# The end of a two-layer attention kernel: which engine adds which exponentials of the last two blocks

## The diff under test

In block 14 quads 6 and 7 are added by DMAs that GpSimd starts, quad 7 only after VectorE has added quad 5 to the same buffer. The folds and the join of block 14 stay with VectorE, but stand behind the scaling of pair 6 and the last block's quad 2. In the last block VectorE adds quad 5 as well, and TensorE sums quads 6, 7 and VectorE's total: three sums where there were four. `end_step` is the semaphore that counts the steps of the end.

```diff
-        LAST_QUADS = {31: 5}
@@ wait_quad_summed
             if g == LAST:
-                engine.wait_ge(end_step, 10)
-            elif g == LAST - 1 and k >= 3:
-                engine.wait_ge(end_step, 1 if k < 5 else k - 1)
+                engine.wait_ge(end_step, 5)
+            elif g == LAST - 1 and 3 <= k <= 5:
+                engine.wait_ge(end_step, 1 if k < 5 else 4)
             elif k in quad_in:
                 engine.wait_ge(quad_in[k], 16 * (g + 1))
@@ GpSimd, add_quad
                 if k < 6:
                     pool.wait_ge(two_added[b], g + 1)
+                elif (g, k) == (LAST - 1, 7):
+                    pool.wait_ge(end_step, 4)
                 else:
@@ GpSimd, behind its loop
+            add_quad(LAST - 1, 6)
+            add_quad(LAST - 1, 7)
@@ TensorE, last block
-                if t in LAST_QUADS:
-                    k = LAST_QUADS[t]
-                    pe.wait_ge(exp_done, MT * LAST + 4 * (k + 1))
-                    last_denominator(k - 5, quad(LAST, k), 3)
             weighted_sum(LAST, 6)
             pe.wait_ge(exp_done, MT * LAST + 28)
-            last_denominator(1, quad(LAST, 6), 3)
+            last_denominator(0, quad(LAST, 6), 2)
             pe.wait_ge(exp_done, MT * BLOCKS)
-            last_denominator(2, quad(LAST, 7), 3)
-            pe.wait_ge(end_step, 13)
-            last_denominator(3, quad_sum(LAST, 0), 3)
+            last_denominator(1, quad(LAST, 7), 2)
+            pe.wait_ge(end_step, 12)
+            last_denominator(2, quad_sum(LAST, 0), 2)
@@ VectorE
             def fold_late(g, b, step):
 
-                if (g, b) == (LAST - 2, 1):
-                    dve.wait_ge(quad_in[7], 16 * (g + 1))
-                if (g, b) == (LAST - 1, 0):
-                    dve.wait_ge(quad_in[2], 16 * (g + 1))
+                dve.wait_ge(quad_in[6 + b], 16 * (g + 1))
                 dve.wait_ge(end_step, step - 1)
@@ VectorE, the order of the end
             join_late(LAST - 2, 3)
-            add_late_quad(5)
-            add_late_quad(6)
+            add_late_quad()
             sum_z(LAST - 2)
             invert(CHUNKS - 2)
-            add_late_quad(7)
-            fold_late(LAST - 1, 0, 7)
-            fold_late(LAST - 1, 1, 8)
-            join_late(LAST - 1, 9)
             add_last_quad(1)
             scale(CHUNKS - 2)
             add_x1(CHUNKS - 2)
             add_last_quad(2)
-            sum_z(LAST - 1)
+            fold_late(LAST - 1, 0, 7)
+            fold_late(LAST - 1, 1, 8)
+            join_late(LAST - 1, 9)
             add_last_quad(3)
             add_last_quad(4)
+            sum_z(LAST - 1)
+            add_last_quad(5)
             copy_last_denominator()
```

More of the change, by code:

```diff
@@ L1339, in add_two_late, with add_late_quad @@
                 nc.vector.tensor_tensor(quad_sum(g, 1)[:], quad(g, 3), quad(g, 4), ALU.add).then_inc(end_step, 1)
-            def add_late_quad(k):
+            def add_late_quad():
                 g = LAST - 1
-                dve.wait_ge(end_step, 3 if k == 5 else k - 2)
-                dve.wait_ge(exp_done, MT * g + 4 * (k + 1))
+                dve.wait_ge(end_step, 3)
+                dve.wait_ge(exp_done, MT * g + 24)
                 total = quad_sum(g, 1)[:]
-                nc.vector.tensor_tensor(total, total, quad(g, k), ALU.add).then_inc(end_step, 1)
+                nc.vector.tensor_tensor(total, total, quad(g, 5), ALU.add).then_inc(end_step, 1)
             def fold_late(g, b, step):
-                if (g, b) == (LAST - 2, 1):
-                    dve.wait_ge(quad_in[7], 16 * (g + 1))
-                if (g, b) == (LAST - 1, 0):
-                    dve.wait_ge(quad_in[2], 16 * (g + 1))
+                dve.wait_ge(quad_in[6 + b], 16 * (g + 1))
                 dve.wait_ge(end_step, step - 1)
@@ L1372, in add_last_quad @@
             def add_last_quad(k):
-                dve.wait_ge(end_step, 8 + k)
+                dve.wait_ge(end_step, 3 + k if k < 3 else 6 + k)
                 dve.wait_ge(exp_done, MT * LAST + 4 * (k + 1))
@@ L1382, in copy_last_denominator @@
                 g = LAST
-                dve.wait_ge(z_mm, 4)
+                dve.wait_ge(z_mm, 3)
                 dve.wait_ge(z_turned_mm, g)
```

## What the kernel has to compute

```python
g_x = _proj(x, Wg, bg).transpose(0, 2, 1)
theta_x = _proj(x, Wt, bt).transpose(0, 2, 1)
phi_x = _proj(x, Wp, bp)
f = jnp.einsum('bnd,bdm->bnm', theta_x, phi_x)
f_div_C = jax.nn.softmax(f, axis=-1)
y = jnp.einsum('bnm,bmd->bnd', f_div_C, g_x)
y = y.transpose(0, 2, 1).reshape(b, Wg.shape[0], h, w)
W_y = jnp.einsum('od,bdhw->bohw', Ww, y) + bw[None, :, None, None]
return W_y + x
```

## Where the time went without the edit

| | |
|---|---|
| time, median of 3 runs | 580.64 us (579.48 to 583.06) |
| the profiled execution: time / span of its slowest core | 580.82 / 579.0 us |
| TensorE busy | 553.7 us, 96% |
| VectorE busy | 479.3 us, 83% |
| ScalarE busy | 339.6 us, 59% |
| GpSimd busy | 402.3 us, 69% |
| a DMA of a quad (1 MB), issue to landing | 7.8 to 8.7 us (medians of the three buffers) |
| core spans | 575.9 to 579.0 us |
| granted TensorE clock | 0.989 to 0.995 |

### One profiled run, no edit

One profiled execution on the slowest core, in us unless ns is written; L12 is line 12 of the kernel. 1 busy time (PEld: TensorE's weight loads), 2 busy tenths in 40 slices (PEclk: granted clock), 3 DMA queues, 4 the chain that ended last, 5 costly groups with the idle time before them and its releaser, 6 DMA issues.

```text
span 579.0 us, 9798 instructions; the slowest of 8 cores (575.9 to 579.0 us)
## 1 busy us (share of the span) xinstructions
PE 553.7 (96%) x3718; PEld 313.6 (54%) x3718; DVE 479.3 (83%) x746; ACT 339.6 (59%) x638; POOL 402.3 (69%) x236
## 2 busy tenths in 40 slices
PE   7999999797999999999999999999999999999996
PEld 2345454666575555565565566556555556555442
DVE  1489898998899888788878888888878888887995
ACT  3241424043326777677676677768667766767792
POOL 3028688989624488989878898888789888888100
PEclk9999999899988999999999999999999999999999
DMA  8630000004385789798886979788797978979300
GB/s 181 145 85 3 1 2 2 3 6 101 86 190 111 144 165 182 160 196 165 173 187 148 203 145 195 167 175 172 156 200 147 197 166 164 183 155 191 72 19 18
DMA packets 14878, 74.71 MB, mean 129 GB/s; under 512 B 2352, under 2 KB 2352, under 8 KB 7344
## 3 DMA queue, kind: packets, MB, share of 16 engines
q0 software_dynamic: 8208, 59.77, 51.3%
q1 hardware_dynamic: 6336, 14.01, 9.9%
q10 hardware_dynamic: 288, 0.32, 0.3%
HBM read 5.93 MB, written 2.10 MB: 14 GB/s over the span
## 4 chain that ended last, share of the span: by engine, by line
PE 75%; DVE 11%; POOL 5%; ACT 4%; issue 2%; DMA 2%; SPq 0%; DVEq 0%; POOLq 0%; ACTq 0%
PE ps L1205 21%; PE ps L1122 20%; PE ps L1098 18%; DVE prod L423 4%; POOL acc L621 3%; PE ps L681 3%; DVE tmax L1325 3%; ACT prob L1306 2%; DVE av L468 2%; DMA weights_headsum<-in_weights 2%; PE ps L1107 2%; PE ps L1142 1%; PE ps L1233 1%; PE ps L703 1%; PE ps L1151 1%
## 5 line engine op out<-in xcount | busy, mean ns | idle before, releaser
L1325 DVE TENSOR_REDUCE tmax<-ps 128x1 f32<-128x512 f32 x512 | 313.8, 683 | 59.1 <-PE ps L1098 58.8
L1306 ACT ACTIVATE prob<-ps 128x512 f32<-128x512 f32 x512 | 265.7, 618 | 79.7 <-PE ps L1205 75.9
L1098 PE MATMUL ps<-ph,th 96*128 96x512 f32 x512 | 208.9, 411 | 1.1 <-DVE av L468 0.7
L1205 PE MATMUL ps<-th,ph 100*128 100x512 f32 x480 | 199.2, 416 | 1.0 <-ACT prob L1306 0.3
L1205 PEld LDWEIGHTS ps<-th,ph 100*128 100x128 f32 x480 | 91.3, 191 | 78.4 <-issue 36.9
L1122 PE MATMUL ps<-prob,gt 128*32 128x512 f32 x1024 | 123.3, 598 | 0.1
L1098 PEld LDWEIGHTS ps<-ph,th 96*128 96x128 f32 x512 | 98.4, 192 | 23.5 <-DVE tmax L1325 5.6
L1009 POOL TENSOR_TENSOR quads_late<-prob 128x2048 f32<-128x2048 f32 x14 | 64.3, 4591 | 15.0 <-ACT prob L1306 15.0
L621 POOL TENSOR_TENSOR acc<-acc,av 128x512 f32<-128x512 f32 x49 | 62.4, 1274 | 14.7 <-DVE attn_lo L447 6.1
L1122 PEld LDWEIGHTS ps<-prob,gt 128*32 128x32 f32 x1024 | 26.9, 109 | 57.9 <-issue 33.6
L1009 POOL TENSOR_TENSOR quads_early<-prob 128x2048 f32<-128x2048 f32 x8 | 36.5, 4567 | 26.8 <-ACT prob L1306 26.8
(11 more groups left out here) (117 smaller groups left out, 521.2 us busy)
## 6 DMA issues: line engine op xcount, KB each, us to landing
quads_late<-prob POOLq DMA_DIRECT2D x28, 1024.0 KB, 8.2
quads_early<-prob POOLq DMA_DIRECT2D x15, 1024.0 KB, 7.8
quads_first<-prob POOLq DMA_DIRECT2D x14, 1024.0 KB, 8.7
xw<-in_x SPq DMA_DIRECT2D x15, 297.0 KB, 5.0
out_dram<-osb SPq DMA_DIRECT2D x8, 256.0 KB, 2.0
th<-kp SPq DMA_DIRECT2D x16, 64.0 KB, 2.0
ph<-kp SPq DMA_DIRECT2D x16, 64.0 KB, 2.0
th<-kp SPq DMA_DIRECT2D x2, 512.0 KB, 10.4
```

The lines of the kernel that those rows point to most:

```text
L1098: nc.tensor.matmul(ps[:, ring_bank("slot", n), :], th[j][0:KR, q0:q0 + P], ph[j][0:KR, (k // 4) * CH:(k // 4 + 1) * CH], start=True, stop= ...
L1205: nc.tensor.matmul(ps[:, score_bank(n), :], ph[j][0:KR + ROWS, t * P:(t + 1) * P], th[j][0:KR + ROWS, cols], start=True, stop=True).then_i ...
L1306: nc.scalar.activation(prob[:, prob_slot(g, t), :], ps[:, score_bank(MT * g + t), :], ACT.Exp).then_inc(exp_done, 1)
L1325: nc.vector.tensor_reduce(tmax[:, m % 2, k % 4, k // 4:k // 4 + 1], ps[:, ring_bank("slot", n), :], AX_X, ALU.max).then_inc(max_free, 1)
```

## Timing with the edit

Change in run time: +1.1%.

The changed kernel took 587.16 us (median of 5 runs, the fastest 586.41), against 580.64 us before. The ratio is 1.0111, with a 95% interval of 1.0079 to 1.0143: slower by 1.1%, some 6.5 us.

What follows compares the result with a forecast made beforehand. The prediction took a hand-over between VectorE and TensorE to bound the end. VectorE's last quad ending 4.6 us later, after the reordered folds, gave 580.6 + 4.6 = 585.2 us, range 583.6 to 587.2.

Steps and rivals of the forecast that it cites:

- the 1% to which I gave the larger chance: Whole kernel: a time within 1% of before had chance 0.68, slower by over 1% 0.28, faster by over 1% 0.04.
- the late zsum: Block 14's folds and join, behind pair 6's scaling and quad 2, end at 566.3; TensorE's transpose comes then, not at 561.3.
- the DMAs: Quads 6 and 7 of block 14: each lands in 8.2 us, both in by 556, before ScalarE wants their slots.
- VectorE still decides: End of kernel: last exponentials end near 572.4, VectorE's quad 5 at 573.9 against 569.29 before, +4.6 us.
- a drop: TensorE's clock falling after its new stall would make the loss more than 4.6 us; no size given.
- three sums for four: Last block's denominator sums on TensorE: one fewer does not count, as TensorE waits for VectorE there.
- The strongest way to the other side: Pair 6 projected some 3 us sooner, folds ending before TensorE reaches the transpose: 578.5 us; no chance of its own given.

## Looking back

### Why the prediction was right in its outcome, and which step failed

The forecast was 585.2 us with a range of 583.6 to 587.2; the time was 587.16 us, inside, at the upper edge. The ratio of 1.0111 lies just past the 1% to which I gave the larger chance.

**The main cause.** The folds and the join of block 14, 4.57 us of VectorE, were put behind the scaling of pair 6, which can't start before TensorE has projected that pair. So block 14's zsum is written 7.84 us later. TensorE, whose transpose of it stands behind score 23, waits 4.86 us, and the last eight scores wait with it. Before the wait is over TensorE's clock falls to half (0.52 granted in the 6.6 us from the transpose on, 1.00 before the change). With nothing else of the change undone, moving the folds back ahead of the scaling cut the end stretch, from the start of VectorE's last negated maximum to the end of its last add, from 43.2 us (the median core with the change; 36.5 before it) to 39.3 us.

**How the 6.1 to 7.0 us add up.** Filling TensorE's wait with 19 matmuls whose results nobody reads kept its clock up and gave 40.7 us: the clock is 1.9 to 2.8 us. Moving the folds back instead gave 38.2 us on the two cores whose clock stayed up: with the clock at 1.00 in both, the place of the folds is another 2.5 us. Giving quad 5 of the last block back to TensorE as well gave 36.5 us: VectorE's extra quad is 1.7 us. The split depends on the order of the steps. Given back alone, with the folds left behind, quad 5 saved nothing, and the stretch was 43.5 to 44.5 us.

**Right: the late zsum.** I said that the scaling would wait for the projection of pair 6 and zsum come at 566.3 us; counted from the same start of the end stretch as in the kernel before, it came at 566.2. VectorE's last quad was forecast for 573.9 and came at 573.5. Each was a sum of durations already in the trace, laid end to end in the new order, with the waits for the other engine put in.

**Right: the DMAs.** I took 8.2 us for a quad and had both in before they were needed. They landed in 7.1 and 8.4 us, before anything waited for them. With the folds back ahead of the scaling and the last block's quad 5 back on TensorE, so that little but the two DMAs was left of the change, the stretch was 36.5 us, as before: no cost, but no gain either of the 4.6 us that they take from VectorE.

**Wrong: "VectorE still decides".** I had the last exponentials end near 572.4 us, before VectorE's last quad, and took VectorE's 4.6 us as the whole loss. They ended at 575.3, counted in the same way, 3 us later, and TensorE read VectorE's total 2.84 us after it was ready. The missing term is TensorE's clock: with the wait filled and the clock at 1.00, the exponentials ended at 572.4. I had named a drop as a risk and given it no size. The granted clock was 0.52 in the 6.6 us behind the wait, and the 16 matmuls of the weighted sums took 3.64 us and not the 1.92 that they take when the wait is filled. By the Trainium skill, "TensorE: Matmul & The Clock Gate", section "Part 1: The HAM clock gate", TensorE has two clocks, 1.2 and 2.4 GHz, and activity is what releases the slower one. By that rule the wait itself brings the slow clock on, and the trace and the filled wait agree: the data came as late, the clock was 1.00, and the stretch 1.9 to 2.8 us shorter. That the total was still inside the range is in part luck: the range had room above the 4.6 us, but no term that filled it.

**Wrong in the changed kernel: three sums for four.** I counted the denominator sum that TensorE no longer makes for nothing, as TensorE would wait for VectorE there. In the kernel before it hardly did: it began to read VectorE's total 0.09 us after it was ready, with no idle time. In the changed kernel TensorE decides, and with quad 5 of the last block given back to it, the fourth sum took 0.86 us and the stretch grew by about 1 us. So leaving it out did save time there, and hid a part of the loss.

**The strongest way to the other side** was that pair 6 is projected some 3 us sooner and the folds end before TensorE reaches the transpose, for 578.5 us. The projection kept its place, 16.7 us into the stretch before and after. With the folds moved back ahead of the scaling they did end in time, and the kernel was still slower than before (1.0047, 1.0019 to 1.0076), since VectorE's extra quad then decides: TensorE waits 2.4 us for it. The shorter VectorE work never showed as time in any of the kernels run.

### What to carry to other kernels

Work taken from an engine is only a gain if the engine has something else ready to run in its place: here the DMAs took 4.6 us from VectorE, and with little but them left it waited 2.6 us for TensorE, 1.1 for ScalarE and 0.4 for a DMA, and was done 1.1 us sooner, which changed nothing. When the order of one engine changes, lay its work out again with the waits in it, and look up where each result stands in the stream of the engine that reads it: TensorE's in-order stream turned one late sum into eight late scores and eight late exponentials. If the new order makes TensorE wait for some microseconds with matmuls still to come, count those matmuls at half clock too.

### What I had not expected of the hardware

The clock's fall is not tied to one length of wait. With the change it fell on all eight cores before the wait of 4.86 us was over: in the 6.25 us up to the transpose the granted clock was 0.81 to 0.96. The core where it fell first (0.81) had it back first and the shortest stretch, 42.59 us; the one where it fell last (0.96) had the longest, 43.50, and the six others lie in the same order between. In the kernel with the transpose moved behind score 31, with 3.90 us ahead of the last sum, it fell on all eight too, but on two only after that sum (1.07 and 1.12 us for it against 1.6 to 1.9). In the kernel with the folds moved back, where the wait ahead of that sum was about 2.4 us on every core, it fell on six of eight, soon after the wait. The same program had a stretch of 38.2 us on one core and 39.7 us on another by this alone. And 19 useless matmuls in the wait made the eight cores agree within 0.04 us.
